# The experts' down projection in plain float32 instead of three float32r products

## What was changed

The gated product `hid` and the weights `w2` go to TensorE as float32, in one matmul call for each step. The rounding and the remainder of both are gone, with their buffers. `hid` has four buffers, `w2` has storage of its own instead of storage shared with the experts' buffers, and a filler keeps the layout. The lags in the planned order are 1.6 and 2.4 steps in place of 2.11, 3.18 and 3.6.

```diff
--- before.py
+++ after.py
@@ -74,13 +74,12 @@
 RECURRENCE_EVENTS = [("ak",), ("ah",), ("sigmoid", 1), ("sigmoid", 2), ("scan",), ("hT",), ("ystat",), ("yn",)]
 Y_OUT = [2.42, 3.28]
 EARLY_AT = [8.55, 4.0]
-W2_AHEAD = 5.35
 LAST_POST_AT = 6.03
 LAST_LAGS = [1.28, 2.56, 6.4, 7.4, 9.21, 1.28, 1.32]
 PV_LAG = 0.38
 FILL_COST = 373.9
 STEP_COST = 3000.0
-MOE_LAG = [2.11, 3.18, 3.6]
+MOE_LAG = [1.6, 2.4]
 
 
 def shares(costs):
@@ -146,7 +145,6 @@
     add(end + 0.2, "pvout", len(UNITS) - 1)
 
     at, us = end + 1.0, 2.2
-    add(at - W2_AHEAD, "w2split")
     add(at + 1.3 * us, "oT", len(UNITS) - 1)
     for n in range(NCH):
         first = at + us * STEPS_MOE * n
@@ -155,7 +153,7 @@
             add(end - EARLY_AT[k] if early else first + us * k, "moe_h", n, k)
 
             add(end + 0.3 if early else first + us * k, "moe_silu", n, k)
-            for lag, ev in zip(MOE_LAG, ("moe_hid", "moe_lo", "moe_y")):
+            for lag, ev in zip(MOE_LAG, ("moe_hid", "moe_y")):
                 add(first + us * (k + lag), ev, n, k)
         add(first + us * (STEPS_MOE + Y_OUT[0]), "y_out", n)
         add(first + us * (STEPS_MOE + Y_OUT[1]), "out", n)
@@ -234,6 +232,7 @@
         o_tok = sb("o_tok", [128, TILES, LAT])
         oT = sb("oT", [LAT, CHUNK])
         x2 = sb("x2", [128, TILES, D])
+        w2_sb = sb("w2_sb", [128, 2 * EXPERTS, D])
         wdT = sb("wdT", [LAT, D])
         w_in = sb("w_in", [128, 5 * LAT])
         wqkv_sb = sb("wqkv_sb", [LAT, 5 * LAT])
@@ -278,18 +277,14 @@
         kpad = [kpad_words[:, p, :].bitcast(bf16).rearrange("p (h k) -> p h k", h=HEADS) for p in range(3)]
         qst = sb_until_experts("qst", [128, 2, TILES * HEADS, SLOTS, HD], bf16)
         P = sb_until_experts("P", [128, 2, GH, CHUNK])
-        w2_sb = sb_until_experts("w2_sb", [128, 2 * EXPERTS, D])
         w_raw = kpad_words[:, 2, :]
         attention.close()
-        w2_hi = sb("w2_hi", [128, 2 * EXPERTS, D], fp32r)
-        hid = sb("hid", [128, 2, CHUNK])
-        hid_hi = sb("hid_hi", [128, HID_BUFS, CHUNK], fp32r)
-        hid_lo = sb("hid_lo", [128, HID_BUFS, CHUNK], fp32r)
+        hid = sb("hid", [128, HID_BUFS, CHUNK])
+        sb("unused", [128, 5120])
         gate_all = sb("gate_all", [128, 2, EXPERTS, CHUNK])
         silu_sb = sb("silu_sb", [128, 2, CHUNK])
         gated_sb = sb("gated_sb", [128, 2, CHUNK])
         rec = sb("rec", [128, 8, CHUNK])
-        w2_lo = sb("w2_lo", [128, 2 * EXPERTS, D], fp32r)
         T1, T2, Z, G = (rec[:, i, :] for i in range(4))
         hT = [rec[:, 4, :], rec[:, 5, :]]
         yb = rec[:, 6, :].rearrange("p (t d) -> p t d", t=TILES)
@@ -359,9 +354,6 @@
         silu_done = sem("silu_done")
         gated_done = sem("gated_done")
         hid_done = sem("hid_done")
-        hi_done = sem("hi_done")
-        lo_done = sem("lo_done")
-        w2_split = sem("w2_split")
         sum_done = sem("sum_done")
         y_done = sem("y_done")
         y_evac = sem("y_evac")
@@ -638,21 +630,6 @@
                     if s >= 2:
                         act.wait_ge(gated_done, s - 1)
                     act.activation(silu_sb[:, s % 2], h1[s % 3], ACT.Silu).then_inc(silu_done, 1)
-                elif event == "w2split":
-
-                    act.wait_ge(late_loaded, 16 * LATE)
-                    act.wait_ge(s1_full, FILLS_TO[-1])
-                    act.wait_ge(kpad_ready[-1], 16 * GH)
-                    act.activation(w2_hi[:, :, :], w2_sb[:, :, :], ACT.Copy).then_inc(w2_split, 1)
-                elif event == "moe_hid":
-                    n, k = at
-                    e = STEPS_MOE * n + k
-                    act.wait_ge(hid_done, e + 1)
-                    if e == 0:
-                        act.wait_ge(s2_full, STEPS_TO[-1])
-                    if e >= HID_BUFS:
-                        act.wait_ge(y_done, e - HID_BUFS + 1)
-                    act.activation(hid_hi[:, e % HID_BUFS], hid[:, e % 2], ACT.Copy).then_inc(hi_done, 1)
                 elif event == "y_out":
                     n, = at
                     act.wait_ge(y_done, STEPS_MOE * (n + 1))
@@ -858,27 +835,18 @@
                         ins = dve.tensor_tensor(gate[:, :, :].rearrange("p e t -> p t e"), sel[:, :, :], per_tile(4),
                                                 ALU.mult)
                     ins.then_inc(gate_steps, 1)
-                elif event == "w2split":
-                    dve.wait_ge(w2_split, 1)
-                    dve.tensor_tensor(w2_lo[:, :, :], w2_sb[:, :, :], w2_hi[:, :, :].bitcast(fp32), ALU.subtract)\
-                        .then_inc(w2_split, 1)
                 elif event == "moe_hid":
                     n, k = at
                     e = STEPS_MOE * n + k
                     dve.wait_ge(gated_done, e + 1)
                     dve.wait_ge(h3_full, e + 1)
-                    if e >= 2:
-                        dve.wait_ge(lo_done, e - 1)
-                    dve.tensor_tensor(hid[:, e % 2], gated_sb[:, e % 2], h3[e % 3], ALU.mult).then_inc(hid_done, 1)
-                elif event == "moe_lo":
-                    n, k = at
-                    e = STEPS_MOE * n + k
-                    dve.wait_ge(hi_done, e + 1)
+                    if e == 0:
+                        dve.wait_ge(exp_done, STEPS_TO[-1])
+                        dve.wait_ge(pv_done, QUADS_TO[-1])
                     if e >= HID_BUFS:
                         dve.wait_ge(y_done, e - HID_BUFS + 1)
-                    buf = e % HID_BUFS
-                    dve.tensor_tensor(hid_lo[:, buf], hid[:, e % 2], hid_hi[:, buf].bitcast(fp32), ALU.subtract)\
-                        .then_inc(lo_done, 1)
+                    dve.tensor_tensor(hid[:, e % HID_BUFS], gated_sb[:, e % 2], h3[e % 3], ALU.mult)\
+                        .then_inc(hid_done, 1)
                 elif event == "sigmoid" and at[1] == 0:
 
                     n = at[0]
@@ -1098,17 +1066,14 @@
                 elif event == "moe_y":
                     n, k = at
                     s = STEPS_MOE * n + k
-                    pe.wait_ge(lo_done, s + 1)
+                    pe.wait_ge(hid_done, s + 1)
                     if s == 0:
-                        pe.wait_ge(w2_split, 2)
+                        pe.wait_ge(late_loaded, 16 * LATE)
                         pe.wait_ge(pv_evac, len(UNITS))
                     elif k == 0:
                         pe.wait_ge(y_evac, n)
-                    first, last = k == 0, k == STEPS_MOE - 1
-                    high, rest = hid_hi[:, s % HID_BUFS], hid_lo[:, s % HID_BUFS]
-                    pe.matmul(pv[:, :], w2_hi[:, k, :], high, start=first, stop=False)
-                    pe.matmul(pv[:, :], w2_hi[:, k, :], rest, start=False, stop=False)
-                    pe.matmul(pv[:, :], w2_lo[:, k, :], high, start=False, stop=last).then_inc(y_done, 1)
+                    pe.matmul(pv[:, :], w2_sb[:, k, :], hid[:, s % HID_BUFS], start=(k == 0),
+                              stop=(k == STEPS_MOE - 1)).then_inc(y_done, 1)
                 elif event in ("ak", "ah"):
                     n, = at
                     acquire((event, n))
```

## The program it belongs to

```python
gate = jnp.sum(jax.nn.one_hot(idx, E, dtype=t.dtype) * w[..., None], axis=1)
hid = jax.nn.silu(jnp.einsum('td,edf->tef', t, w1)) * jnp.einsum('td,edf->tef', t, w3)
y_e = jnp.einsum('tef,efd->ted', hid, w2)
y = jnp.einsum('ted,te->td', y_e, gate)
return res + y.reshape(b, s, D)
```

## Baseline

| what | value |
|---|---|
| time, median of 3 runs | 533.78 us (532.2 to 534.85) |
| span of the profiled execution | 532.3 us |
| TensorE busy | 447.7 us (84%) |
| VectorE busy | 393.2 us (74%) |
| ScalarE busy | 296.1 us (56%) |
| GpSimd busy | 231.5 us (43%) |

### Its profile

One profiled execution on the slowest core, in us unless ns is written; L12 is line 12 of the kernel. 1 busy time (PEld: TensorE's weight loads), 2 busy tenths in 40 slices (PEclk: granted clock), 3 DMA queues, 4 the chain that ended last, 5 costly groups with the idle time before them and its releaser, 6 DMA issues.

```text
span 532.3 us, 7910 instructions
## 1 busy us (share of the span) xinstructions
PE 447.7 (84%) x2789; PEld 248.8 (47%) x2822; DVE 393.2 (74%) x634; ACT 296.1 (56%) x523; POOL 231.5 (43%) x292
## 2 busy tenths in 40 slices
PE   3465998998889889977998998878879889889885
PEld 2333543334343425543434432346557667667663
DVE  2847779887959575789887793046996988898795
ACT  2112855774576647654676677754646545545643
POOL 6512353356320433441213202056476585586573
PEclk9767999999999999999999999979999999999999
DMA  3062100000001000100012000030004004000000
GB/s 95 0 218 79 41 2 0 1 1 1 1 14 29 1 1 1 41 2 1 1 42 119 0 1 4 0 159 0 0 1 179 2 0 174 5 1 2 20 1 20
DMA packets 9158, 16.78 MB, mean 32 GB/s; under 512 B 1504, under 2 KB 8352, under 8 KB 8352
## 3 DMA queue, kind: packets, MB, share of 16 engines
q1 hardware_dynamic: 8016, 16.06, 8.8%
q10 hardware_dynamic: 1104, 0.22, 0.2%
HBM read 13.06 MB, written 1.11 MB: 27 GB/s over the span
## 4 chain that ended last, share of the span: by engine, by line
PE 48%; DVE 25%; ACT 11%; issue 8%; POOL 6%; DMA 1%; ACTq 0%; DVEq 0%; POOLq 0%
PE pv L1033 11%; PE s L1015 9%; DVE negm L766 8%; ACT P L615 6%; DVE hid_lo L880 5%; PE s L989 4%; PE s L986 3%; ACT qkT L589 2%; DVE hid L872 2%; PE s L1095 2%; PE s L1097 2%; PE misc L957 2%; PE s L1096 2%; PE s L991 2%; PE misc L1042 1%
## 5 line engine op out<-in xcount | busy, mean ns | idle before, releaser
L615 ACT ACTIVATE P<-s 128x512 f32<-128x512 f32 (+1 forms) x304 | 165.8, 574 | 94.7 <-PE s L1015 91.5
L766 DVE TENSOR_REDUCE negm<-s 128x1 f32<-128x640 f32 (+6 forms) x176 | 176.9, 1026 | 50.0 <-PE s L991 48.4
L549 POOL TENSOR_TENSOR gated_sb<-silu_sb,gate_all 128x512 f32<-128x512 f32 x64 | 92.3, 1450 | 54.5 <-ACT silu_sb L640 40.6
L1015 PE MATMUL s<-q2T,kpad_words 128*128 128x512 bf16 (+3 forms) x367 | 102.0, 327 | 7.0 <-ACT P L615 4.4
L523 POOL TENSOR_SCALAR_AFFINE_SELECT P<-P 128x512 f32<-128x512 f32 x64 | 42.4, 664 | 146.6 <-ACT P L615 146.6
L1033 PE MATMUL pv<-P,vaug 128*32 128x512 f32 (+3 forms) x768 | 82.5, 502 | 5.8 <-POOL P L523 5.3
L989 PE MATMUL s<-kpad_words,qkT 128*128 128x128 bf16 (+3 forms) x254 | 69.1, 306 | 6.8 <-DVE negm L766 5.1
L640 ACT ACTIVATE silu_sb<-s 128x512 f32<-128x512 f32 x64 | 38.2, 599 | 64.8 <-PE s L1097 61.4
L1015 PEld LDWEIGHTS s<-q2T,kpad_words 128*128 128x128 bf16 x384 | 32.4, 98 | 73.0 <-ACT P L615 59.3
L880 DVE TENSOR_TENSOR hid_lo<-hid,hid_hi 128x512 fp32r<-128x512 f32 x64 | 62.7, 980 | 2.6 <-ACT hid_hi L655 2.5
L991 PE MATMUL s<-msk,idh 128*128 128x128 bf16 x256 | 53.7, 224 | 1.2 <-DVE negm L766 1.2
(11 more groups left out here) (172 smaller groups left out, 589.4 us busy)
## 6 DMA issues: line engine op xcount, KB each, us to landing
gate_all<-gate_rows SPq DMA_DIRECT2D x4, 2048.0 KB, 7.2
kpad_words<-qkT SPq DMA_DIRECT2D x16, 128.0 KB, 2.6
kpad_words<-in_w SPq DMA_DIRECT2D x1, 2048.0 KB, 7.8
xin<-in_x SPq DMA_DIRECT2D x4, 256.0 KB, 4.2
w_sb<-in_w SPq DMA_DIRECT2D x1, 1024.0 KB, 9.6
out<-rec SPq DMA_DIRECT2D x2, 256.0 KB, 2.3
out<-A SPq DMA_DIRECT2D x2, 256.0 KB, 2.3
W_sb<-in_W SPq DMA_DIRECT2D x1, 128.0 KB, 9.4
```

What stands on the lines that cost most here:

```text
L549: pool.tensor_tensor(gated_sb[:, e % 2], silu_sb[:, e % 2], gate_all[:, n % 2, k // 2, :], ALU.mult)\
L615: act.activation(P[:, quad % 2, heads[0]:heads[-1] + 1, 0:w], s2[s % 2][:, 0:w * len(heads)].rearrange("p (j q) -> p j q", q=w), ACT.Exp, ...
L766: dve.tensor_reduce(negm[:, u % 2, t, heads[0]:heads[-1] + 1], src, axis=AX.X, op=ALU.max, negate=True).then_inc(s1_free, 1)
L1015: last = pe.matmul(s2[s % 2][:, w * i:w * (i + 1)], part[:, GH * g + j, 128 * (kt % TILES):128 * (kt % TILES + 1)], q2T[:, u % 2, CHUNK - ...
```

## Forecast, written ahead of the run

TensorE was taken as nearly the limit of the experts' 64 steps, but waiting for VectorE. +11 - 14.5 - 1.9 - 1.4 = -7 us, plus a little for freer VectorE, gave 526 us (518 to 536, 8 of 10 cases).

## On the chip

Faster: a run takes 1.6% less time than it did.

The changed kernel takes 524.75 us (median of 4 runs, 523.57 to 525.77), the kernel before 533.81 us beside it: ratio 0.9842, 95% interval 0.9815 to 0.9869.

The account below looks back on a forecast made before the run.

Parts of the forecast that it names:

- Main cause: Experts' steps, before the down projection: with rounding and subtraction removed, most of TensorE's 18.5 us of waits go, 14.5 us less.
- the float32 product: Down projection on TensorE: one float32 product for three float32r costs 0.17 us more per step, 11 us over 64 steps.
- the new order: Before the down projection: a lag of 2.4 steps instead of 3.6 gives TensorE less slack, leaving some 4 us of waits.
- the freer VectorE: First chunk: VectorE loses 63 us of subtractions that delay the recurrence and last gate; a little gain, no size given.
- The weights' rounding: In front of attention's last exponentials on the chain: the one-off rounding of the weights on ScalarE goes, 1.9 us less.
- The tail: Last step at the very end: loses 0.62 + 0.98 us of latency and gains 0.17, about 1.4 us less.
- The rival forecast of a slower kernel: Down projection: waits stay at 18 us under another releaser, TensorE pays 11 us in full, 542 us; slower given 0.15.

## Afterwards

### Why the prediction was right

526 us was forecast and 524.75 measured; "faster" was right. The main cause is the one that was named: the rounding and the remainder of each step are gone, which brought 18.1 us, twice the whole gain. That the sum came out so near is in part luck: the float32 product was priced 8.3 us too dear (11 us in place of 2.7) and the new order 5.3 us too cheap (4 us in place of 9.3), and the two errors cancelled most of each other. The runs give this path from the kernel before to the changed one, each step a difference of two measured kernels (medians; the third step also subtracts the second). The steps were taken in this order; in another order the same sum would divide otherwise.

| step | us |
|---|---|
| one float32 product in place of three float32r, nothing else (534.32 to 537.05) | +2.7 |
| weights no longer rounded during attention (528.23 with it put back, 524.75 without) | -3.5 |
| TensorE no longer waits for rounding and remainder (537.05 - 3.5 to 526.47) | -7.1 |
| rounding and remainder gone from ScalarE's and VectorE's queues (526.47 to 515.45) | -11.0 |
| shorter lags in the planned order (515.45 to 524.75) | +9.3 |
| sum | -9.6 |

The result itself is 9.1 us: the kernel before took 533.81 us there, and 534.32 beside the first of these runs.

- **Main cause: right, but the wait is the smaller part of it.** The forecast was that most of TensorE's 18.5 us of waits for the remainder would go. They did: 19.3 us over the stage became 3.0. But of the 18.1 us only 7.1 came because TensorE no longer waits for the two operations. 11.0 us came because they no longer stand in two in-order queues: in the old order, with both put back and nobody reading them, the kernel took 526.47 us in place of 515.45, and in the chain of work that is followed back from the last instruction the unread remainder on VectorE alone held 13.4 us, against 1.3 for the rounding. Of the 11.0 us 6.3 fell in the first chunk and 1.2 in each full one. So the freer VectorE, to which the prediction gave only "a little" in the first chunk, weighed more than the wait.
- **The float32 product: right in size, wrong in effect.** 0.86 us against 3 x 0.23 us per step was right, and 11 us over 64 steps was added in full. With the product alone changed the kernel took 537.05 us, 2.7 more (1.2 to 3.7 by the interval): where TensorE waits, a longer product first fills waits (19.3 us fell to 14.7). In the changed kernel, with fewer waits, putting three float32r products back saved 5.5 us. The step that failed is adding a cost on TensorE and the end of its waits as if they were independent.
- **The weights' rounding: right place, too small.** 1.9 us of ScalarE were forecast; with the rounding put back the changed kernel took 528.23 us, 3.5 more. Its subtraction on VectorE also held up GpSimd's mask (634 to 1,992 ns), and TensorE, busy for 0.24 of 2 us while it waited, then stood at a granted clock of 0.50 (1.2 GHz).
- **The new order: right sign, wrong wait.** Less slack for TensorE was to leave some 4 us of waits for the gated product; 3.0 us were left. Not foreseen was the wait for the copied accumulator: 4.1 us and the restarts at three boundaries, and moving that copy forward by half a step took 524.75 to 519.9 us. Altogether the shorter lags cost 9.3 us: with the old lags the changed kernel took 515.45 us. That is why a full chunk took 41.3 us before and after. Along the path above it went from 41.33 us to 42.43 with the float32 product, to 40.32 without TensorE's wait, to 39.13 without the work and to 41.35 with the shorter lags.
- **The tail: right.** It was forecast 1.4 us shorter. From the start of the last step's multiply on GpSimd to the end the profiled executions took 9.9 us before (522.38 to 532.3) and 8.0 after (513.71 to 521.7), 1.9 us less.
- **The rival forecast of a slower kernel**, waits that stay under another releaser while TensorE pays 11 us, did not come about. But such waits can be made: with the rounding and the remainder put back unread at the shorter lags, TensorE waited 15.2 us for the gated product and the kernel took 544.65 us.

It stays open how the 7.1 us divide between the wait itself and the fewer buffers, and no run put back the remainder without the rounding.

### What to carry to other kernels

Work that nobody on the critical path reads can still cost its place in an in-order queue, so weigh a removed operation by what stands behind it as well as by who waits for it. Do not add a longer instruction to a removed wait: ask first how much of the wait the instruction would have filled (here 2.7 us of cost were left of 11). When a chain gets shorter, change the work first and the order by itself: here the tighter order gave back half of what the removed work had brought.

### What the runs showed of the hardware

- A float32 matmul with 512 columns took 0.86 us, in two records, against 0.23 us from start to start for a float32r one; after a wait the float32 one of the down projection took 1.10 to 1.14 us.
- GpSimd's mask of 0.63 us took 1.99 us beside a VectorE subtraction of two SBUF inputs; GpSimd's gate multiply took 1302 ns in the mean in the changed kernel with the old lags, and 1470 ns with the unread rounding and remainder put back beside it.
- Work that nobody reads, 40 us on ScalarE and 63 us on VectorE, cost 11.0 us at its old place in the order and 19.9 us (524.75 to 544.65) at the shorter lags, where ScalarE waited 70.9 us in front of it.
- One idle stretch of TensorE (busy 0.24 of 2 us) was followed by a granted clock of 0.50 to 0.70 from 349 to 357 us in the kernel before, so that the products after it started 0.43 us apart in place of 0.23.
